# Scores keep three double PSUM banks for 80 of 128 exponentials, in a two-block transformer layer

**Profiler page.** One profiled execution on the slowest core, in us unless ns is written; L12 is line 12 of the kernel. 1 busy time (PEld: TensorE's weight loads), 2 busy tenths in 40 slices (PEclk: granted clock), 3 DMA queues, 4 the chain that ended last, 5 costly groups with the idle time before them and its releaser, 6 DMA issues.

```text
span 259.0 us, 4242 instructions; the slowest of 8 cores (253.4 to 259.0 us)
## 1 busy us (share of the span) xinstructions
PE 234.2 (90%) x1483; PEld 131.6 (51%) x1483; DVE 179.9 (69%) x458; ACT 168.1 (65%) x217; POOL 62.1 (24%) x60
## 2 busy tenths in 40 slices
PE   7599787849988898979999999999998999999995
PEld 3286421213232222635435655654445898877993
DVE  3927479996878789877689448729598766764453
ACT  5215898984978989658897768788885212322521
POOL 1000900000061000011016411252313644567210
PEclk9965999997999999999999999999999999999999
DMA  4600000000000000067069971464523675997000
GB/s 112 189 2 0 0 3 1 3 0 0 3 0 1 3 0 0 3 204 283 28 156 237 245 177 74 102 173 145 161 82 81 176 238 123 223 218 160 0 3 22
DMA packets 8879, 23.50 MB, mean 91 GB/s; under 512 B 1144, under 2 KB 3610, under 8 KB 8858
## 3 DMA queue, kind: packets, MB, share of 16 engines
q1 hardware_dynamic: 8710, 23.02, 33.2%
q10 hardware_dynamic: 148, 0.20, 0.5%
HBM read 22.93 MB, written 0.29 MB: 90 GB/s over the span
## 4 chain that ended last, share of the span: by engine, by line
PE 71%; DVE 17%; ACT 6%; issue 2%; DMA 1%; POOL 0%; ACTq 0%; DVEq 0%; POOLq 0%
PE PS L1007 17%; PE PS L1164 14%; PE PS L1182 13%; PE PS L993 7%; ACT E L470 5%; PE PS L1094 3%; PE PS L974 2%; PE PS L1115 2%; PE PS L1067 2%; PE PS L966 1%; DMA bias_rows<-bias 1%; PE PS L1100 1%; DVE qy L605 1%; DVE qy L599 1%; PE PS L1031 1%
## 5 line engine op out<-in xcount | busy, mean ns | idle before, releaser
L470 ACT ACTIVATE E<-PS 128x1024 f32<-128x1024 f32 x128 | 123.2, 1028 | 19.4 <-PE PS L993 19.0
L323 POOL TENSOR_TENSOR HM<-PU,CB 128x512 f32<-128x512 f32 x37 | 47.8, 1298 | 83.1 <-DVE PU L801 63.7
L1007 PE MATMUL PS<-E,VS 128*32 128x512 f32 x512 | 63.2, 612 | 0.0
L801 DVE SCALAR_TENSOR_TENSOR PU<-PT,PS 128x512 f32<-128x512 f32 x40 | 27.4, 687 | 31.9 <-ACT PT L488 27.6
L488 ACT ACTIVATE PT<-PS 128x512 f32<-128x512 f32 x40 | 23.9, 597 | 37.3 <-PE PS L1164 37.1
L1164 PE MATMUL PS<-XT,W 128*128 128x256 f32 x160 | 42.1, 385 | 0.7 <-ACT OS L420 0.7
L1182 PE MATMUL PS<-HM,W 128*128 128x256 f32 x160 | 41.3, 380 | 1.0 <-POOL HM L323 0.5
L993 PE MATMUL PS<-QKT 32*128 32x512 f16 x256 | 34.1, 384 | 8.4 <-ACT E L470 7.3
L1182 PEld LDWEIGHTS PS<-HM,W 128*128 128x128 f32 x160 | 30.0, 190 | 5.9 <-POOL HM L323 1.1
L1164 PEld LDWEIGHTS PS<-XT,W 128*128 128x128 f32 x160 | 29.0, 190 | 7.3 <-ACT OS L420 1.6
L993 PEld LDWEIGHTS PS<-QKT 32*128 32x128 f16 x256 | 8.9, 91 | 44.1 <-ACT E L470 35.0
(11 more groups left out here) (186 smaller groups left out, 279.6 us busy)
## 6 DMA issues: line engine op xcount, KB each, us to landing
W<-experts SPq DMA_DIRECT2D x20, 512.0 KB, 5.9
CB<-spread SPq DMA_DIRECT2D x40, 256.0 KB, 5.4
X<-x SPq DMA_DIRECT2D x2, 256.0 KB, 3.8
wL<-late SPq DMA_DIRECT2D x1, 432.0 KB, 5.2
wB<-bias SPq DMA_DIRECT2D x1, 208.0 KB, 5.8
wE<-early ACTq DMA_DIRECT2D x1, 194.0 KB, 3.7
gu_raw<-w_gate SPq DMA_DIRECT2D x1, 176.0 KB
gu_raw<-w_up SPq DMA_DIRECT2D x1, 176.0 KB
```

Of the source, the lines that this page charges most:

```text
L323: return ops.tensor_tensor(HM[:, n % HRING, :, :], PU[:, n % HRING, :, :], CB[:, c % CSLOTS, k:k + ITEM, :], ALU.mult)
L470: nc.scalar.activation(E[:, g % ERING, :, :], PS[:, b:b + 2, :], ACT.Exp, scale=SCALE0).then_inc(S["exp_act"], 1)
L801: STT(PU[:, n % HRING, :, :], PT[:, n % PRING, :, :], 1.0, src, ALU.add, ALU.mult)\
L1007: last = MM(PS[32 * c:32 * c + 32, VALUES_BANK, :], VS[:, k, HG * n + c, :], E[:, u // 2 % ERING, u % 2, :], start=(k == 0), stop=(k == NT ...
```

**Old kernel.**

| what | value |
|---|---|
| time, median of 3 runs | 260.46 us (259.91 to 261.47) |
| profiled execution, its own time | 260.92 us |
| its span in the trace, slowest core | 259.0 us (cores 253.4 to 259.0) |
| mean granted clock of TensorE, by core | 0.974 to 0.993 |
| TensorE matmul busy | 234.2 us (90%) |
| VectorE busy | 179.9 us (69%) |
| ScalarE busy | 168.1 us (65%), of which exponentials 123.2 us |
| GpSimd busy | 62.1 us (24%) |
| exponentials, first and last start | 29.3 and 195.8 us |
| chain of waits that ended last | PE 71%, DVE 17%, ACT 6% |

**Computes.**

```python
x  = L0_attn_x                       # (2, 1024, 128)
xn = _layernorm(x)
# layer 0: attention of 16 heads of 8 (q and k normalised) beside a quantised FFN of 352
x  = x + attn0(xn) + fp4_linear(_silu(fp4_linear(xn, w_gate)) * fp4_linear(xn, w_up), w_down)
xn = _layernorm(x)
# layer 1: linear attention of 4 heads of 32, beside 160 experts of 64, top 8 by a sigmoid router
probs = _sigmoid(xn @ router_w.T + expert_bias); top_w, top_idx = top_k(probs, 8)
routed = sum over experts of combine[t, e] * (_silu(xn @ w_gate[e].T) @ w_down[e].T)
shared = _silu(xn @ w_gate_shared.T) @ w_down_shared.T
x  = x + linear_attention(xn) + routed + shared
```

**Patch.**

`WIDE` goes from 64 to 80. Duos 64 to 79 thus rotate through three double banks. Items scheduled at 64 to 79 take bank 7 alone. Items between 80 and p0 (of which there is one, c0) take 4, 5 or 7, and the first user of 4 or 5 waits for exponential 80 in place of 64. The order table is unchanged.

```diff
         VALUES_BANK, ACC_BANK = 6, 7
-        WIDE = DUOS // 2
+        WIDE = DUOS * 5 // 8
         BUFFER = [g % 3 if g < WIDE else g % 2 for g in range(DUOS)]
```

**Predicted.** TensorE was taken to bound the kernel in the stage and behind it. Losses of 5 to 6, about 2 and 3 us, with half a microsecond gained, were put at net about 10.5 us: 271.0 us, range 266.0 to 275.5 us.

**After the run.** Slower: a run takes 5.8% more time than it did.

The changed kernel takes 274.91 us (272.73 to 275.43, 4 runs) beside 260.19 us (258.15 to 261.47, 4 runs) for the kernel before: a ratio of 1.058, 95% interval 1.048 to 1.067. It is slower by 14.7 us.

The account below looks back on a forecast made before the run.

Parts of the forecast that it names:

- TensorE bounds, and what it loses isn't won back: Duos 64 to 79 and behind: TensorE is busy 6.58 of 8 us, then 11.98 of 12 us, so losses there stay.
- The first group of items: o2, f0, u3, o3, a0, qt1, f1, d0, d1 through bank 7: about six open hand-offs of about 0.85 us, 5 to 6 us lost.
- The second group: X0, a1, f2, r0 through bank 7: two to three hand-offs, about 2 us lost.
- The wait of d2 for the drain of s0: s0 to d2: s0's drain stands behind the expert choice until 124.65 us; d2, before at 121.78 us, waits, 3 us lost.
- Half a microsecond gained by the third double bank: Scores, duos 64 to 79: exponentials run on longer, but ScalarE isn't the limit; estimated gain half a microsecond.
- The sum, a net loss of about 10.5 us: Duos 64 to 79: losses of about 10.5 to 11 us, with a gain of half a microsecond; net about 10.5 us.
- The way to the other side: Hand-offs fall into TensorE's idle time, deeper scores win about 2 us: 258.5 us; faster by over 0.5% given 0.04.

**Why the prediction was right in its mechanism, and short by the clock.**

**The main cause.** The 15 other items scheduled between duos 64 and 79 must all go through one PSUM bank, so that TensorE, which bounds the kernel there, stands through their drains (below, a hand-off is one fill, its drain and the start of the next fill). Take as the stage the time from the transposes of o1, just ahead of duo 64, to those of the combine weights (c0) at duo 82. At full clock it takes 35.63 us in place of 25.14 us: 10.5 us for the shared bank. The waits also let TensorE's granted clock fall, which adds 1.6 us on a usual core (a stage of 37.25 us; seven of eight cores are like it) and 6.0 us on the slowest (41.62 us). That core entered its stage 2.9 us earlier than the slowest core of the kernel before (97.82 and 100.72 us), so in the profiled executions the spans differ by 10.5 + 6.0 - 2.9 = 13.6 us; the medians differ by 14.7 us.

Two kernels show the causes apart. With all 15 items put through the one bank, but scores left on two double banks, the kernel took 277.51 us, so the loss needs no third double bank. With matmuls of no use put into the waits of that kernel it took 271.41 us, and its stage 35.63 us at a granted clock of 1.00, so the clock is a real part.

**TensorE bounds, and what it loses isn't won back: right.** From the transposes of the combine weights (c0) to the end, the kernel before took 133.14 us and the changed one 133.16 us on its slowest core. All of the loss is in the stage ahead of them.

**The first group of items, nine from o2 to d1, forecast at about six open hand-offs of 0.85 us, 5 to 6 us: right.** At full clock the way from o1, just ahead of the group, to X0, just behind it, went from 15.16 to 20.88 us, 5.7 us more. TensorE's waits for the single bank are 0.5 to 0.8 us each. The 0.85 us were right as a whole and not in their parts. From the start of f0's fill to that of u3's took 0.32 us before and 1.20 us after, 0.88 us more: the drain is 0.56 us of it, and the two signals, forecast at some 0.25 us, show as 0.09 us (the fill ends at 101.53 us, the drain runs from 101.56 to 102.12 us, the next fill starts at 102.18 us). The rest is that fills ran partly over one another before: 0.32 us from start to start, where one shows as 0.49 us.

**The second group, X0, a1, f2, r0, forecast at two to three hand-offs, about 2 us: right.** X0 to r0 took 1.27 us before and 3.31 us after on a core at full clock, 2.0 us more.

**The wait of d2 for the drain of s0, which stands behind the choice of the experts on VectorE, forecast at 3 us: right at full clock.** The way from r0 over s0 to d2 took 4.63 us before and 7.55 us after on a core at full clock, 2.9 us more, of which the way from d2 to c0 gave back 0.2 us (4.08 us before, 3.89 us after). But the wait isn't worth 3 us to whoever removes it. With d2 moved ahead of the router the wait was gone and the kernel took 275.45 us, the same: the choice of the experts then started 2.4 us later, part of that at the low clock, and TensorE waited 1.1 us for exponentials.

**Half a microsecond gained by the third double bank: missed, nothing was gained.** The one wait for an exponential in the stage, 0.5 us, is gone from the changed kernel, but it didn't set the pace there. X0 is transposed from rows that VectorE normalises behind the drain of d1, and from the start of d1 to the start of X0 both kernels take 5.20 us; TensorE's wait for these rows went from 0.8 to 1.9 us. In the kernel with one item bank and two double banks for the scores, the parts of the stage (o1 to X0, to r0, to d2, to c0), each on a core at full clock, take 20.87, 3.32, 7.54 and 3.89 us, beside 20.88, 3.31, 7.55 and 3.89 us in the changed kernel. Its median is 2.6 us higher (277.51 and 274.91 us, with ratios whose intervals overlap); what that comes from isn't settled.

**The sum, a net loss of about 10.5 us, left out the clock.** The three forecast losses add up to 10 to 11 us, and less the half microsecond to 9.5 to 10.5 us, so that 10.5 us was their upper end. At full clock the three groups measure 5.7 + 2.0 + 2.7 = 10.5 us (unrounded). That the net forecast fits this so closely is in part luck: the gain that it took off never came, and the losses in the middle of their range already add up to 10.5 us. Measured were 14.7 us; the time of 274.91 us is 3.9 us above the forecast 271.0 us, inside the range and near its upper end of 275.5 us. The step that failed is that the matmuls in and behind the waits were priced at full clock, with no term for its fall. In the changed kernel the granted clock is 0.91 over the stage on a usual core and 0.79 on the slowest, and 16 value matmuls that take 1.92 us took up to 3.64 us. Since the metric is the slowest core, the worst of the eight counts. The kernel with `WIDE` at 72 shows it too: the part with one item bank took 20.87 us on a core at full clock and 24.97 us on one at 0.79 (mean granted clock of that part), and the kernel 270.19 us beside 260.44 us.

The Trainium skill, "TensorE: Matmul & The Clock Gate", section "A second HAM failure mode: psum-queue depth-cycling", tells of a kernel that cycles through PSUM banks with frequent small idle times of TensorE between groups of matmuls, in which the clock goes back and forth between its two levels. The traces agree: a stage with a dozen waits of 0.4 to 0.9 us and one or two of 1.9 to 3.1 us had a granted clock of 0.91 and less, and with the waits filled it had 1.00. They don't tell when the clock falls: on one core it was down after waits of 0.8 us at most, on another it stayed at 1.00 through the same ones for 20.88 us.

**The way to the other side, 258.5 us by waits that fall into idle time: didn't occur.** TensorE had 2.1 us of waits in the stage before, and 11.1 us after on a usual core.

**What to carry to other kernels.**

Count PSUM banks by who would have to wait for them: a bank taken from a chain of short fills on the bounding engine cost about a drain and 0.3 us for each item (0.88 us with a drain of 0.56 us), while a third buffer for an engine that isn't the limit brought nothing. Ask of every added wait on TensorE whether it is one of many close together, and price the matmuls behind them at the lower clock level as well. Before moving an item out of a long wait, look at what then starts later: here a wait of 2 to 3 us was taken away, the stage got 0.7 us shorter and the kernel no faster.

**What the runs showed of the hardware that was not expected.**

Matmuls that do nothing made a kernel faster: 14 of them, in waits that were there anyway, brought a kernel from 277.51 to 271.41 us, with the stage's granted clock at 1.00 on all cores, where a usual core had 0.91 without them.

The fall of the clock isn't the same on all cores of one execution, though they run one program with one order. In the changed kernel seven cores had a stage of 37.2 to 37.4 us and one had 41.6 us; with `WIDE` at 72 the part with one bank took 20.9 us on four cores and 25.0 us on four. Where the clock stays up the cores agree closely: 25.13 to 25.14 us for the stage of the kernel before on all eight.
